# Two slots of the second mixers: out projection one slot later, third gate's z and ScalarE's silu group one slot sooner

**Trace summary.** One profiled execution on the slowest core, in us unless ns is written; L12 is line 12 of the kernel. 1 busy time (PEld: TensorE's weight loads), 2 busy tenths in 40 slices (PEclk: granted clock), 3 DMA queues, 4 the chain that ended last, 5 costly groups with the idle time before them and its releaser, 6 DMA issues. The chain is left out here.

```text
span 3421.8 us, 25114 instructions
## 1 busy us (share of the span) xinstructions
PE 2768.3 (81%) x7782; PEld 1183.2 (35%) x7782; DVE 2786.7 (81%) x2257; ACT 1775.4 (52%) x2375; POOL 2238.4 (65%) x1102
## 2 busy tenths in 40 slices
PE   6777777765667988888898888888898887688899
PEld 2222222454223333333333333333333332234344
DVE  6999999542349999999999999999999999588200
ACT  5766777222355656555655556555565654234211
POOL 3697399001329898898898899898898888401000
PEclk7899899878879999999999999899999999989899
DMA  1011011156525454554554554554555545321000
GB/s 65 31 47 39 20 50 55 39 188 238 183 76 184 173 183 168 184 176 166 189 186 159 194 184 165 185 176 164 190 180 176 188 173 202 111 83 50 13 19 25
DMA packets 164438, 451.46 MB, mean 132 GB/s; under 512 B 22833, under 2 KB 51697, under 8 KB 164273
## 3 DMA queue, kind: packets, MB, share of 16 engines
q1 hardware_dynamic: 158544, 428.89, 36.5%
q0 software_dynamic: 5760, 20.97, 1.5%
HBM read 414.94 MB, written 34.87 MB: 131 GB/s over the span
## 5 line engine op out<-in xcount | busy, mean ns | idle before, releaser
L1397 POOL TENSOR_TENSOR mix_prod<-mix_spread,mix_h 128x1024 f32<-128x1024 f32 x512 | 1355.1, 2649 | 205.8 <-DVE mix_h L1823 118.3
L1931 PE MATMUL mix_banks<-mix_prod,kept_ident 128*128 128x512 f32 x2048 | 1022.9, 624 | 63.2 <-POOL mix_prod L1397 35.2
L1447 ACT ACTIVATE mix_side_in<-mix_dt,mix_neg_a 128x1024 f32<-128x1024 f32 x384 | 437.3, 1141 | 283.1 <-DVE mix_h L1823 279.1
L1931 PEld LDWEIGHTS mix_banks<-mix_prod,kept_ident 128*128 128x128 f32 x2048 | 396.9, 198 | 481.5 <-issue 302.9
L1809 DVE TENSOR_TENSOR mix_banks<-mix_banks,mix_dtu 128x1024 f32<-128x1024 f32 x384 | 466.9, 1216 | 6.2 <-POOL mix_dtu L1387 4.7
L1823 DVE TENSOR_TENSOR_SCAN mix_h<-mix_side_in,mix_state,mix_banks 128x1024 f32<-128x1024 f32 x192 | 450.6, 2347 | 20.2 <-ACT mix_side_in L1447 3.0
L1823 DVE TENSOR_TENSOR_SCAN mix_h<-mix_side_in,mix_banks 128x1024 f32<-128x1024 f32 x192 | 439.1, 2287 | 22.8 <-ACT mix_side_in L1447 5.3
L410 POOL TENSOR_TENSOR mix_drive<-mix_drive,mix_du 128x1024 f32<-128x1024 f32 x128 | 304.8, 2397 | 146.7 <-ACT mix_drive L481 146.5
L1921 PE MATMUL mix_banks<-mix_parts,kept_sel 96*128 96x512 bf16 x384 | 154.6, 403 | 221.3 <-DVE mix_h L1823 214.5
L1407 POOL TENSOR_TENSOR mix_side_in<-mix_spread,mix_dtu 128x512 f32<-128x512 f32 x256 | 326.7, 1276 | 0.1
L633 DVE TENSOR_TENSOR_SCAN mix_h<-mix_banks,mix_state,mix_drive 128x1024 f32<-128x1024 f32 x128 | 296.2, 2340 | 9.7 <-POOL mix_drive L410 5.0
(11 more groups left out here) (270 smaller groups left out, 4409.1 us busy)
## 6 DMA issues: line engine op xcount, KB each, us to landing
mix_spread<-par_rows SPq DMA_DIRECT2D x640, 512.0 KB, 3.9
mix_c_row<-c_rows SPq DMA_DIRECT2D x40, 512.0 KB, 3.5
exa_f<-f SPq DMA_DIRECT2D x32, 512.0 KB, 6.7
slot_outputs<-exa_inter POOLq DMA_DIRECT2D x32, 512.0 KB, 7.4
ln_zp<-slot_outputs SPq DMA_DIRECT2D x8, 2048.0 KB, 8.0
first_acc<-xT SPq DMA_DIRECT2D x8, 512.0 KB, 7.4
x_scratch<-first_acc POOLq DMA_DIRECT2D x8, 512.0 KB, 3.2
fw_scratch<-mix_res SPq DMA_DIRECT2D x8, 512.0 KB, 5.5
```

What stands on the lines that cost most here:

```text
L1397: pool.tensor_tensor(prod[:, un % 2, :], spread[:, i % SLOTS, :], h[:, un % HR, :], ALU.mult).then_inc(prod_ready, 1)
L1447: act.activation(drive[un % 2] if pooled(un) else side_in[:, un % 2, :], dt[:, at // NS, :], ACT.Exp, scale=neg_a[:, way(p), at:at + 1]).t ...
L1931: mm = pe.matmul(y_bank[:, hf, :], k.ident[:], half(prod[:, un % 2, :], hf), start=False, stop=True, skip_group_check=True)
```

**Starting point.**

| | us |
|---|---|
| median of 3 runs | 3428.57 |
| lowest and highest | 3422.34, 3428.93 |
| the profiled execution's own time | 3423.55 |
| its span | 3421.8 |
| TensorE matmul busy | 2768.3 (81%) |
| VectorE busy | 2786.7 (81%) |
| ScalarE busy | 1775.4 (52%) |
| GpSimd busy | 2238.4 (65%) |

**Computes.**

```python
def _mamba(x, Win, convw, convb, Wx, Wdt, bdt, Alog, Dp, Wout):
    xz = x @ Win
    xi, z = jnp.split(xz, 2, axis=-1)
    xi = jax.nn.silu(_causal_dwconv(xi, convw, convb))
    xdbc = xi @ Wx
    ...
    dt = jax.nn.softplus(dt_in @ Wdt + bdt)
    A = -jnp.exp(Alog)
    y = _selective_scan(xi, dt, A, Bm, Cm, Dp)   # h = exp(dt*A)*h + dt*u*B ; y = sum over states of h*C, + u*D
    return y * jax.nn.silu(z) @ Wout
...
yf = _layernorm(_mamba(x, fw...) + x, fwn_w, fwn_b)
yb = _layernorm(flip(_mamba(flip(x), bw...)) + x, fwn_w, fwn_b)
y = yf + yb
```

**Modification.** Three slot numbers move, in the list of bank order and in the three engines' side work alike. The out projection of the second half's first 128 features goes from TensorE's slots 16 to 18 to slots 17 to 19, and ScalarE's copy of it from slot 19 to 20. The two halves of z of the third group go from slots 44, 45 to 43, 44. ScalarE's group of silu functions with its two table loads (silu of that z, and of two channel groups of the next pass) goes from slot 46 to 45.

```diff
@@ class Steps
-                for g, at in enumerate(((12, 13), (29, 30), (44, 45), (55, 56))):
+                for g, at in enumerate(((12, 13), (29, 30), (43, 44), (55, 56))):
                     order += [(at[h], 2, ("z", p, g, h)) for h in range(2)]
             if p >= 1:
-                for n, s in enumerate((3, 6, 16, 23)):
+                for n, s in enumerate((3, 6, 17, 23)):
                     order.append((s, 0, ("out", p - 1, n % 2, n // 2)))
@@ mixer1, ScalarE's side work
-                    for n, s0 in enumerate((6, 9, 19, 26)):
+                    for n, s0 in enumerate((6, 9, 20, 26)):
                         if s == s0:
                             keep_out(p - 1, n % 2, n // 2)
...
-                for s0, gate, shaped in ((14, 0, ()), (31, 1, ()), (40, None, (0, 1)), (46, 2, (2, 3)), (57, 3, ())):
+                for s0, gate, shaped in ((14, 0, ()), (31, 1, ()), (40, None, (0, 1)), (45, 2, (2, 3)), (57, 3, ())):
@@ mixer1, TensorE's side work
-                    for g, at in enumerate(((12, 13), (29, 30), (44, 45), (55, 56))):
+                    for g, at in enumerate(((12, 13), (29, 30), (43, 44), (55, 56))):
                         if s in at:
                             zg(p, g, at.index(s))
                 if behind:
-                    for n, s0 in enumerate((3, 6, 16, 23)):
+                    for n, s0 in enumerate((3, 6, 17, 23)):
                         if s0 <= s < s0 + 3:
                             project(p - 1, n % 2, n // 2, s - s0)
```

**Outcome.** New time over old: 0.9976, so close to no change.

The changed kernel takes 3416.11 us (median of 16 runs, 3410.24 to 3421.55), the kernel before on the same chip 3424.69 us (16 runs, 3416.71 to 3428.93): 8.6 us less. The ratio is 0.9976 with a 95% interval of 0.9969 to 0.9984, which is 5.5 to 10.6 us of 3424.69. Single runs of one kernel differ here by up to 12 us, more than the whole gain, so one pair of profiles proves nothing by its spans; what counts is which waits are gone.

The account below looks back on a forecast made before the run. VectorE was taken to bound the kernel in the second mixers, so only its idle time could be won: 6.7 us at the gate plus 2.5 us by the silu group, 9 us, giving 3419.5 us, range 3412 to 3427.

Parts of the forecast that it names:

- The gate's term: Second mixers, VectorE's wait before the gate for TensorE's sums: 11.3 - 4.6 = 6.7 us won, in seven of eight passes.
- The silu term: Second mixers, scans waiting for a decay factor behind ScalarE's silu group: one slot sooner wins 2 to 3 us of 8.3.
- The margin of half a microsecond: Second mixers, TensorE's z of slot 43 behind the tap convolution: the next drive keeps about half a microsecond of margin.
- The way to a slower kernel: z in slot 43 and moved group delay drives, products, a decay some 2 us in seven passes: 3436 us; slower 0.06.
- A reading without weight in the sum: Second mixers, VectorE's idle time in the table of waits' 2000 us: about 57 us, some behind the last pass.

**Why the prediction was right, and where a term was not.**

The forecast was 9 us less (6.7 at the gate and 2.5 by the silu group), 3419.5 us from the median given first, with 52% for faster by over 0.2%. Measured were 8.6 us less, from 3424.69 to 3416.11 us (ratio 0.9976, interval 0.9969 to 0.9984). That the two sums lie so close is partly luck: the gate gave a little more than its term and the silu group less than half of its own, and the interval of 5.5 to 10.6 us would have held other sums as well. The 3419.5 us started from a median of three runs that lay 3.9 us above the later one of 16.

**Main cause.** In TensorE's queue the out projection no longer stands ahead of the sums of y that the first gate (VectorE's product y*silu(z), L1717) waits for, in seven of the eight passes. Before, VectorE, which has little other idle time in the second mixers, waited 0.8 to 1.17 us there in each of the seven; after, it does not wait. Laid side by side instruction by instruction, VectorE gains 7.1 us at these seven places, of 8.6 us from the first drive to the last gate of these mixers. With the projection moved alone the kernel took 3413.36 us against 3424.12 and, in a second measurement, 3414.48 against 3424.04 us: the entire gain. With everything but the projection moved it took 3427.84 us against 3424.12, and the gate's waits stayed (12.1 us, of which 4.6 lie behind the last pass).

The Trainium skill, Perfetto Trace Analysis, "Optimization Strategy", advises to find the gaps of the most contended engine, to see which semaphore each waits for, and to make that dependency start sooner; the trace agrees, with 7.1 us for one order turned round on another engine.

**The gate's term** was forecast as 11.3 - 4.6 = 6.7 us, all waits at gates but the one behind the last pass, and is 7.1. The idle entries of the seven gates add up to 6.5 us, the 0.2 us left over belong to another gate. The rest is that a gate which does not wait starts about 0.09 us ahead of the recorded end of the scan before it (in the trace after 1788.11 against 1788.20), so each removed wait gives back a little more than its entry. The 4.6 us behind the last pass stayed, as forecast.

**The silu term** was wrong in size: of the 8.3 us that scans (L1823) wait for a decay factor behind ScalarE's silu group, the forecast counted 2 to 3 us as won, and no gain was measured. Moved with z but without the projection, the group gave 3427.84 us against 3424.12 (interval of the ratio 0.9998 to 1.0019), and on top of the projection 3415.54 against 3414.48 us. The forecast's reasoning was that two scans and two drives (VectorE's products that make a scan's input, L1809) lie again between the scan that releases ScalarE and the scan that starves. That was right; the shrinking by 0.16 us per pass, from 1.31 to 1.15, that it drew from this was not a gain. It also took the starved scan for the one that needs the second decay behind the group; it needs the first, which in one pass of the trace before ended at 1670.88 + 1.14 = 1672.02, and the scan started at 1672.05. Before the change this scan stood behind a drive:

```profile
1669.53 1.21 DVE L1809 TENSOR_TENSOR mix_banks<-mix_banks,mix_dtu 128x1024 f32<-128x1024 f32 x1
```

After the change the scan that waits stands behind a scan:

```profile
1660.92 2.29 DVE L1823 TENSOR_TENSOR_SCAN mix_h<-mix_side_in,mix_banks 128x1024 f32<-128x1024 f32 x1
1664.33 2.29 DVE L1823 TENSOR_TENSOR_SCAN mix_h<-mix_banks,mix_side_in 128x1024 f32<-128x1024 f32 x1 [1.12 <-ACT mix_banks L1447]
1666.53 1.21 DVE L1809 TENSOR_TENSOR mix_banks<-mix_banks,mix_dtu 128x1024 f32<-128x1024 f32 x1
1667.83 2.29 DVE L1823 TENSOR_TENSOR_SCAN mix_h<-mix_side_in,mix_banks 128x1024 f32<-128x1024 f32 x1
```

The wait shown fell from 1.31 to 1.12 us, but the two cannot be compared as they stand. A scan behind a drive has 0.09 us of idle time even when nothing is late (1666.53 + 1.21 = 1667.74, start 1667.83), so the 1.31 us before cost 1.22. A scan behind a scan starts about 0.09 us ahead of the recorded end when nothing is late (before the change at 1667.35, with the scan ahead ending at 1667.44), so the 1.12 us after cost 1.21. The list of waits showed some 3 us less; side by side it is 1.8 us, nearly all of it (0.92 and 0.63) in the two passes in which VectorE has a residual to add at slot 45, and these the forecast had named.

**The margin of half a microsecond** that the forecast gave the next drive, with TensorE's z moved to slot 43 behind the tap convolution, did not hold in the first pass. It was read in a later pass, where VectorE has two normalisations at slots 43 and 44 (0.73 us each); the first pass has no pass behind it and none of this work, and its drives waited 0.17 and 0.26 us, 0.6 us side by side. With z moved alone the same two waits came. So silu and z together give 1.8 - 0.6 = 1.2 us in the trace, and the measured times show none of it; whether it is lost elsewhere or lies within their scatter stays open.

**The way to a slower kernel** that the forecast named, z and the moved group holding up drives, products and a decay by 2 us in each of seven passes, did not come: the drives behind z lost 0.6 us, in one pass.

**A reading without weight in the sum.** The idle time of VectorE from 1000 to 3000 us was given as about 57 us; the table of waits adds up to 60 us, of which 34 lie behind the last gate.

**What to carry to other kernels.**

On a saturated engine, look for the entry that waits for another engine's queue, and ask what stands in that queue ahead of the awaited work and has no hurry: putting it behind cost nothing here. Moving a blocking group by a slot only moved its wait here, except where more work of the waiting engine then lay between release and need; count that work for the new place, in the first pass as well as in a middle one. And price a wait by start-to-start times against an undisturbed neighbour, not by the idle entry, which carries the ordinary gap or hides it.

**What the runs showed of the hardware.**

**TensorE's granted clock fell within passes and stalled the saturated engine, and not at all of the same places in every execution.** In the second trace of the kernel before, windows (from:to, length, busy us and count of PE, PEld, DVE, ACT and POOL, granted clock, DMA share, GB/s):

```profile
2910.00:2920.00 10.00, 5.97 (x14) 1.93 (x12) 9.73 (x7) 2.35 (x3) 9.51 (x5) 1.00 0.55 206
2920.00:2930.00 10.00, 9.07 (x16) 3.95 (x17) 7.99 (x6) 5.32 (x5) 5.93 (x3) 0.66 0.54 189
```

and its timeline there:

```profile
2920.93 0.61 PE L1921 MATMUL mix_banks<-mix_parts,kept_sel 96*128 96x512 bf16 x1 [2.71 <-DVE mix_h L1823]
...
2921.76 3.62 PE L1931 MATMUL mix_banks<-mix_prod,kept_ident 128*128 128x512 f32 x4
...
2925.17 2.86 PE L1869 MATMUL mix_banks<-kept_xn,mix_win 128*128 128x512 f32 x4
...
2928.50 1.23 DVE L1809 TENSOR_TENSOR mix_banks<-mix_banks,mix_dtu 128x1024 f32<-128x1024 f32 x1 [1.82 <-PE mix_banks L1921]
```

TensorE had idled 2.71 us; then four matmuls of sums took 3.62 us where they take 1.88 at full clock. The clock averages 0.66 in that window, so it ran in part at the lower of its two levels, 1.2 GHz, and the drive behind lost 1.8 us. The idle time alone does not bring this about. In the first trace of the kernel before, TensorE idled as long at the same place, the clock stayed at 1.00, and the sums took 1.88 us:

```profile
2919.40 0.39 PE L1921 MATMUL mix_banks<-mix_parts,kept_sel 96*128 96x512 bf16 x1 [2.69 <-DVE mix_h L1823]
...
2919.84 1.88 PE L1931 MATMUL mix_banks<-mix_prod,kept_ident 128*128 128x512 f32 x4
```

The second trace of the changed kernel shows the same 2.69 us and no stall. The other six traces have the stall here: one of the kernel before, one of the changed kernel, both with the projection moved alone, that with z and the silu group moved and that with z moved alone. Such stalls are one reason why single spans differ by more than the change is worth.

**A VectorE instruction with two SBUF inputs took longer when a GpSimd instruction was under way as it began.** Within the second mixers the first step of the softplus (L1701, both inputs in SBUF) took 1.20 to 2.02 us in the trace after, the drive (L1809, one input in PSUM) 1.20 to 1.23 us. The six longest of the 31 first steps (1.23 to 2.02 us) began while a GpSimd instruction ran, and each ended about 1.08 us after the end of that one, as here (2553.54 and 2554.62):

```profile
2552.27 1.27 POOL L1407 TENSOR_TENSOR mix_side_in<-mix_spread,mix_dtu 128x512 f32<-128x512 f32 x1
2552.61 2.01 DVE L1701 SCALAR_TENSOR_TENSOR mix_dt<-mix_dt,mix_ex 128x1024 f32<-128x1024 f32 x1
```

The other 25 took 1.20 us; with them no GpSimd instruction was running, or it ended within 0.06 us. The third step (L1709), also with two SBUF inputs, took 1.20 us throughout. The Trainium skill, GPSIMD Engine Reference, "Key points", says that GpSimd shares its SBUF interfaces with VectorE and that instructions with two SBUF inputs contend for them; these times agree with that, but no run here took GpSimd's work away to show it.
